# Attention scores on 64 rows of the array instead of 128, heads alternating between its halves

### What is the reference?

```python
attn = jnp.einsum('bhqd,bhkd->bhqk', q, k) * SCALE
attn = jax.nn.softmax(attn, axis=-1)
out = jnp.einsum('bhqk,bhkd->bhqd', attn, v)
```

### What was edited?

Each score product reads only the 64 rows, 0 to 63 or 64 to 127, that hold its head. So that neighbouring products take different halves, the bank b of a sequence now belongs to head `HEAD_OF[b]`, in the order 0, 2, 1, 3. The weighted sums read the exponentials by bank and still write the partitions of head j. The first call of `weighted` for a sequence now writes the partitions of heads 0 and 2 instead of 0 and 1. The keys' tile keeps its layout and its zeros.

```diff
+HEAD_OF = (0, 2, 1, 3)
...
                 for g in range(2):
-                    for j in (2 * half, 2 * half + 1):
-                        ins = pe.matmul(bank(p, j, HALF, g * N, (g + 1) * N), keys[p][:, j, g, s * HALF:(s + 1) * HALF],
-                                        qm[p][:, g, :], start=True, stop=True)
+                    for b in (2 * half, 2 * half + 1):
+                        j = HEAD_OF[b]
+                        r = 64 * (j // 2)
+                        ins = pe.matmul(bank(p, b, HALF, g * N, (g + 1) * N),
+                                        keys[p][r:r + 64, j, g, s * HALF:(s + 1) * HALF], qm[p][r:r + 64, g, :],
+                                        start=True, stop=True)
                 ins.then_inc(st_ps[p], 1)
...
                 for g in range(2):
                     for s in range(2):
-                        for j in (2 * part, 2 * part + 1):
+                        for b in (2 * part, 2 * part + 1):
+                            j = HEAD_OF[b]
                             ins = pe.matmul(ps[32 * j:32 * j + 32, 4 * p, g * N:(g + 1) * N], va[p][:, s, 4 * g + j, :],
-                                            pT[p][:, s, 2 * j + g, :], start=(s == 0), stop=(s == 1))
+                                            pT[p][:, s, 2 * b + g, :], start=(s == 0), stop=(s == 1))
```

### What did one profiled run look like?

The page is one execution under the profiler, slowest core; times in us unless marked ns, Lnnn a source line. Parts: engine busy times, 40 slices in busy tenths (PEclk is TensorE's granted clock), DMA queues, the critical chain, the costliest instruction groups (busy, mean ns, idle before and its releaser), DMA issues.

```text
span 3090.5 us, 57960 instructions
## 1 busy us (share of the span) xinstructions
PE 2571.4 (83%) x19616; PEld 2207.4 (71%) x19616; DVE 1723.3 (56%) x5227; ACT 1012.6 (33%) x1887; POOL 1538.4 (50%) x1759
## 2 busy tenths in 40 slices
PE   4568888888888888888888888888499999999970
PEld 3457767777767777777777777777388888888860
DVE  3357766777677766777777777677412121221219
ACT  0023344334433343334333333334222222222210
POOL 0225555555555555555555555555534545445440
PEclk8778988888888988898888898889699999999995
DMA  6900000000000000000000000000032323323217
GB/s 182 231 22 13 11 14 13 16 10 11 12 15 11 10 11 10 13 8 9 8 12 10 8 9 9 13 8 8 14 91 80 93 78 91 87 79 102 82 58 198
DMA packets 161733, 135.90 MB, mean 44 GB/s; under 512 B 45974, under 2 KB 132692, under 8 KB 161704
## 3 DMA queue, kind: packets, MB, share of 16 engines
q1 hardware_dynamic: 67016, 80.24, 8.9%
q10 hardware_dynamic: 53184, 43.16, 5.5%
q0 software_dynamic: 41504, 12.13, 2.2%
HBM read 85.58 MB, written 71.29 MB: 51 GB/s over the span
## 4 chain that ended last, share of the span: by engine, by line
PE 44%; DVE 20%; issue 17%; POOL 8%; DMA 5%; ACT 4%; SPq 2%; DVEq 1%; POOLq 1%; ACTq 0%
PE ps L555 13%; PE ps L614 10%; POOL choice_y L1017 6%; PE ps L565 6%; PE ps L623 4%; DMA choice_y<-rt,eu 4%; PE ps L595 4%; DVE rt L1218 3%; DVE mx L1130 3%; PE ps L568 2%; DVE qkb L1226 2%; PE ps L604 2%; PE ps L542 2%; DVE qm L1271 2%; ACT qkb L825 1%
## 5 line engine op out<-in xcount | busy, mean ns | idle before, releaser
L555 PE MATMUL ps<-qm,keys 128*82 128x164 f32 x4096 | 728.1, 331 | 81.4 <-DVE qm L1271 81.4
L555 PEld LDWEIGHTS ps<-qm,keys 128*82 128x82 f32 x4096 | 622.8, 167 | 116.3 <-issue 77.6
L784 ACT ACTIVATE big<-ps 82x656 f32<-82x656 f32 x512 | 363.8, 711 | 782.5 <-PE ps L555 782.5
L1017 POOL DMA_INDIRECT choice_y<-rt,eu x384 | 366.7, 955 | 404.8 <-DVE rt L1324 303.2
L1130 DVE TENSOR_REDUCE mx<-ps 82x4 f32<-82x656 f32 x512 | 411.8, 835 | 174.6 <-PE ps L595 168.1
L971 POOL DMA_INDIRECT slots_x<-x,scu x256 | 367.3, 1435 | 111.2 <-issue 111.2
L871 ACT ACTIVATE big<-ps,b1c 128x656 f32<-128x656 f32 x256 | 206.7, 807 | 558.2 <-PE ps L736 558.2
L747 PE MATMUL ps<-spare,big 128*128 128x128 f32 (+1 forms) x3072 | 365.2, 277 | 1.5 <-DVE rt L1324 1.5
L747 PEld LDWEIGHTS ps<-spare,big 128*128 128x128 f32 (+1 forms) x3072 | 335.0, 176 | 15.9 <-issue 1.8
L736 PE MATMUL ps<-keys,spare 128*128 128x328 f32 x1024 | 328.5, 469 | 17.6 <-DVE keys L1300 15.5
L1309 DVE TENSOR_SCALAR em<-number 128x5 f32<-128x5 f32 x64 | 11.0, 172 | 574.3 <-DMA choice_y<-rt,eu 574.1
(11 more groups left out here) (144 smaller groups left out, 3479.4 us busy)
## 6 DMA issues: line engine op xcount, KB each, us to landing
spare<-in_w SPq DMA_DIRECT2D x128, 256.0 KB, 2.6
slots_x<-zeros ACTq DMA_DIRECT2D x4, 5289.0 KB, 51.0
spare<-slots_x SPq DMA_DIRECT2D x64, 322.5 KB
choice_y<-zeros ACTq DMA_DIRECT2D x32, 328.0 KB
store<-in_x SPq DMA_DIRECT2D x64, 108.0 KB
choice_y<-rt,eu POOLq DMA_INDIRECT x384
big<-choice_y ACTq DMA_DIRECT2D x16, 320.0 KB
spare<-choice_y ACTq DMA_DIRECT2D x16, 320.0 KB
```

The source lines that it names most:

```text
L555: ins = pe.matmul(bank(p, j, HALF, g * N, (g + 1) * N), keys[p][:, j, g, s * HALF:(s + 1) * HALF], qm[p][:, g, :], start=True, stop=True)
L784: act.activation(pT[p][:, s, 4 * half:4 * half + 4, :].rearrange("p (b g) n -> p b (g n)", b=2), R[p][0:HALF, 2 * half:2 * half + 2, 0:2 * ...
L1017: pool.indirect_dma_start(choice_y[:, :], bass.IndirectOffsetOnAxis(ap=eu[p][0:m, c:c + 1], axis=0), ey[p][0:m, c, :], None, bounds_check= ...
```

### What were the times without the change?

| | before |
|---|---|
| median of 3 runs | 3090.7 us (3090.38 to 3091.99) |
| profiled execution | 3092.16 us |
| its span | 3090.5 us |
| mean granted TensorE clock | 0.883 |
| TensorE products busy | 2571.4 us (83%) |
| TensorE weight loads busy | 2207.4 us (71%) |
| VectorE busy | 1723.3 us (56%) |
| GpSimd busy | 1538.4 us (50%) |
| ScalarE busy | 1012.6 us (33%) |
| score products (line 555) busy, mean of one | 728.1 us, 331 ns |

### What was expected?

The prediction took TensorE as the fullest engine in attention, with waits for VectorE between score calls. Gains before the maxima and at clock dips left some 2.5 us in each of 32 pairs, 80 us: 3010 us, range 2920 to 3110.

### Faster or slower?

| | before | after |
|---|---|---|
| median | 3091.23 us (3090.38 to 3091.99, 4 runs) | 3237.07 us (3235.96 to 3240.88, 4 runs) |
| span of the profiled execution | 3090.5 us | 3239.2 us |
| mean granted TensorE clock, whole span | 0.883 | 0.801 |
| the same, 300 to 2200 us (attention) | 0.88 | 0.75 |
| TensorE products busy | 2571.4 us | 2612.2 us |

A forecast was written before the change was run, and what follows sets the result against it.

The forecast's parts named there:

- A score instruction every 75 ns instead of 149: Score calls in attention: alternating row groups overlap, about 75 ns per instruction instead of 149, saving some 300 us of TensorE time.
- About 0.1 us for a change of form: TensorE at changes of product shape: estimated 0.1 us for a dozen more per pair, taking back some 40 us.
- Most of the gain is hidden behind waits for VectorE: Score calls beside VectorE's way to oT or filling the wait for qkb: most of the remaining saving shortens nothing.
- the last call in front of the second maxima: Last score call before the maxima: worth some 0.3 us in two of the four halves.
- 2 to 3 us gained at each of two dips of the clock in a pair, half of it given back: Low-clock stretches in attention: 2 to 3 us per dip, two dips per pair, half given back as dips last longer.
- The sum: Whole attention stage: some 2.5 us gained in each of 32 pairs of about 68 us, 80 us in all.
- that the halves with the first attention get no new fall of the clock: The two halves running at full clock: the forecast sum counted no loss from a new clock fall there.
- the other case: New qkb waits bring a clock fall into the two full-clock halves: 2 us net loss per pair, 3150 us; slower 0.18.
- my reason: Clock in attention: more TensorE gaps make dips last longer, and new qkb waits might bring falls into full-clock halves.

### Why was the prediction wrong?

It forecast 3010 us, faster, from shorter score calls that gain in the stretches at the low clock. The kernel took 3237 us, where it took 3091 us before. The main cause is the granted clock of TensorE: its mean over the attention stage fell from 0.88 to 0.75, because the array has less work there. Before, the clock fell to half twice in a pair of sequences and was low for 15.6 us of it; now it falls four times and is low for 34.1 us. The direct evidence is the kernel before with half of its score products left out and the rest still on 128 rows: it does less, contains nothing of the change, and took 3234 us at a clock of 0.795 over the whole span, against 3237 us and 0.801. The return path is shown too: with each 64-row product made twice, the alternating kernel did more work and took 3140 us, at a clock of 0.87 in the stage.

A pair of sequences runs through four halves of the schedule, named here by the attention that the light sequence, the one in its projections and maxima, is in: two with the first attention, two with the second. Before, the clock fell once in each of the two with the second attention; now it falls once in each of the four.

Point by point:

- **A score instruction every 75 ns instead of 149: right in its mechanism.** Sixteen take 1.35 us where they took 2.39. Both hold the tail of the last one; without it an instruction starts every 139 ns before and every 70 ns after, so the 149 was somewhat long. Products on 64 rows that alternate between the halves of the array overlap. With all products of a call in the same half, eight took 1.34 us, as on 128 rows. The Trainium skill, "TensorE: Matmul & The Clock Gate", in "Why this matters for your kernels", says that a single product with few rows takes as long as one with all, and that the gain lies in running tiles together; the traces agree (for eight products 1.31 us on 128 rows, 1.34 us on 64 rows in one half, 0.79 us alternating).
- **About 0.1 us for a change of form: the right size at the place where it can be read.** After a call of 64-row products the next form starts 0.13 us later than after the same length of 128-row products (1.28 against 1.15 us), where the form did not change before. The Trainium skill, "TensorEngine Tiling (Array Packing)", in "Key Properties", says that changing the tiling mode drains TensorE; the trace agrees in direction. What all changes of form cost in the end is open: the kernel with each product made twice stays 48 us above the kernel before, and its clock was a little lower as well, 0.879 against 0.884.
- **Most of the gain is hidden behind waits for VectorE: right, and even stronger than said.** The call that fills the wait for qkb, on which the products for the maxima depend, saved 1.04 us and was followed by 1.05 us of waiting. For the last call in front of the second maxima I had counted 0.3 us; from the first product for the maxima to the weighted sums it is 2.28 us (1535.07 to 1537.35) where it was 2.29 us (1516.98 to 1519.27), because TensorE now waits 0.37 us for the maxima of VectorE. That term is zero.
- **2 to 3 us gained at each of two dips of the clock in a pair, half of it given back: the term existed, but was too large.** The count of dips was right. The two halves with the second attention, where the dips began before, went from 34.80 to 33.79 us in a pair: 1.0 us for both instead of the 2.5 us that I counted. That shorter score calls do help under a low clock is shown by putting the 128-row calls back in those halves alone: 36.50 us in a pair, and 3277 us in all.
- **The sum: loosely made.** Two times 0.3 us and half of 4 to 6 us are 2.6 to 3.6 us in a pair, not 2.5, and a pair takes 63.35 us in the kernel before, not 68. Neither would have changed the direction.
- **The step that failed: that the halves with the first attention get no new fall of the clock.** The sum put nothing down for it. The prediction named the other case, gave it 3150 us with a net loss of 2 us in a pair, and left 0.18 for every way to a slower kernel. In the new trace TensorE is busy 0.95 and 1.63 of 2 us around the waits for qkb and for the maxima, and then the clock goes to 0.50. These two halves went from 28.55 to 34.47 us, a loss of 5.9 us in a pair; the net is 4.9 us, and 32 pairs give 157 us, where 146 were measured. Weighted sums, output projections and projections, at half speed, are what costs: 32 instructions of weighted sums took 3.51 us where they took 1.90.
- **Why the clock fell: my reason was half right.** I had blamed gaps, that is, missing busy time. Two kernels with 64-row products whose single calls last as long as before the change (1.34 us) separate it. Where both halves of the array worked, by making each product twice, the clock in the stage was 0.87. Where one half worked at a time, it was 0.67 to 0.68, and the kernel took 3597 us, although its wait for qkb was only 0.42 us. TensorE was once busy for 15.95 of 16 us with the clock at half throughout. Of its 65 stretches at half clock 28 lasted longer than 10.3 us, up to 47.8 us; before the change, and with each product made twice, none did. So the rows in use count beside the time, and it seems that the rows of zeros in the 128-row products had helped to hold the clock. They do not keep it down every time: one such stretch ended after 6 us of busy TensorE, like one in the kernel before. The Trainium skill, "TensorE: Matmul & The Clock Gate", in "Part 1: The HAM clock gate", says that the throttled state is the default and that activity releases it. The low clock after less work agrees (0.75 against 0.88), but the section speaks of how busy TensorE is, and the kernel with 64-row products one after the other was busy and at half clock for 16 us; there the measurement decides.
- **The order of the heads: no part of it.** With the new order alone, on 128 rows, the kernel took 3093 us, ratio 1.0007.
- **Is it only the wait for qkb? No.** With 64 rows only in the halves with the second attention, where no score call runs just ahead of the wait for qkb, the kernel took 3147 us. The time saved there went into a wait for VectorE's xh, up to 1.31 us, and the clock in the stage was 0.82 to 0.83; one of these halves grew from 16.76 to 19.40 us, the other shrank from 18.04 to 17.15 us. With 64 rows only in the halves with the first attention it took 3277 us. The losses are 54 and 185 us alone and 146 together: a low clock that starts in one half lasts into the next, where a call of eight instructions takes 2.45 us on 128 rows and 1.39 us on 64.

What stays open is how the chip weighs rows against time in granting the clock, why it comes back in some busy stretches of one-sided 64-row products and not in others, and how much of the 48 us of the kernel with each product made twice is the changes of form. In the kernel with half of the products left out the exponentials were also all 1; whether such values matter for the clock is not known either. None of this was tried.

### What carries over to other kernels?

Before work is taken out of TensorE on a core that also waits for other engines, ask what the saved time turns into: if it turns into waiting, the work was perhaps holding the clock for all that follows. A quick test is to leave out half of the products in question in their old form: here that gave 3234 us where the packing gave 3237. If the test makes the kernel slower, packing is unlikely to make it faster. Take the saving where the following chain is shortened too, and compare the granted clock of the stage before comparing instruction lengths.

### What did the runs show of the hardware that I had not expected?

- With score products on half of the rows, all of a call in the same half, the clock comes back late: TensorE was busy for 15.95 of 16 us at 0.50, and of 65 stretches at half clock 28 were longer than 10.3 us; in the kernel before none of 60 is.
- Fewer rows can be much slower: 64-row products without alternating, the same in number and nearly the same in time, cost 504 us, 16% of the kernel.
- Leaving out 2,048 of the 4,096 score instructions cost 143 us.
- The changed kernel falls into a fixed rhythm: the halves repeat with the same four lengths (17.04, 16.75, 16.33 and 18.14 us, each within 0.02 us) pair after pair, while three of the four in the kernel before vary, one of them from 14.09 to 15.67 us.
